# Bucket mixing on two row tiles of TensorE, a PSUM bank each, in an attention and mixture-of-experts layer on eight cores

## The chip, the cores and the metric

One Trainium2 chip, all 8 of its cores, one launch. Each core takes one half (1024 tokens) of one of the 4 batch entries. The metric is the device time in microseconds of the slowest core. The cores exchange nothing.

## The reference

A layer norm, then attention and a feed-forward block side by side, both added to the input. What bears on the change is the "sink" attention, 12 of the 16 heads: every 32-token bucket of a head attends to itself and to a mixture of all 64 buckets.

```python
xn = _layernorm(x)                       # x: (4, 2048, 256) f32, 64 buckets of 32 tokens
out = x + attn(xn) + ffn(xn)
# attn: 4 local heads (three neighbouring buckets), 12 sink heads (dh = 64):
feats = concatenate([bq.sum(2), bk.sum(2)], axis=-1)        # sums over a bucket's tokens
R = softmax(relu(einsum('bud,bdv->buv', feats, sort_w)))    # 64 x 64 gate of each head
bk_r = einsum('buv,bvtd->butd', R, bk)                      # each bucket's mix of all buckets
bv_r = einsum('buv,bvtd->butd', R, bv)
# keys and values of bucket u: concatenate([bk_r, bk]), concatenate([bv_r, bv])
# ffn: 2 shared experts (hidden 512), 64 routed experts (hidden 64), top 8, softmax weights
```

## The kernel before

The kernel mixes the normed rows first and projects afterwards: keys of the mix are (R xn) W. Heads go in pairs p. Pairs 0 and 1 are local, pairs 2 to 7 (`SINKS`) are sinks. One list, `SCHEDULE`, sets the order of all steps, and every engine walks through it and does its own part of each step; so the list's order is each engine's order. The 8 PSUM banks are given out in rotation to the steps in `BANKED`, in the list's order; a step waits (`wait_free`) until the step that had its bank 8 banked steps earlier has been evicted.

**Mixing.** `rows_x` holds all 2048 normed rows of the batch entry with buckets on the partitions: a partition is one half (16 tokens) of one bucket, so 64 buckets x 2 halves = 128 partitions, and `rows_x[:, t, :]` is the t-th row of every half. It is filled by 16 DMAs (`regroup`, from SP, which is SyncE's queue), one for each 128-token tile. For a pair, `gate` (32 own buckets x 2 heads x 2 x 64 buckets x 2) holds R with zeros between, and 4 transposes (`turn_gate`, step "rt") turn it into `rt` (128 partitions x 2 heads x 2 halves x 32 own buckets): a row for half r of bucket v has R in the columns of half r, and zeros in those of the other half. The step ("mix", p, g, c) multiplies 4 of the 16 row tiles, for the half c of the model dimension: stationary `rows_x[:, t, c::2]` (128 x 128, f32), moving all 128 columns of `rt`, and fills a bank (128 x 512). There are 4 groups g and 2 values of c for each pair, 48 mix steps in all. ScalarE (ACT) copies the bank to `mixed_h` rounded to fp32r, VectorE (DVE) writes the rest to `mixed_l`. Both hold two groups by turns. ("sorted", p, g) then projects the group to keys and values by matmuls in three fp32r passes (`project`, L556 to L558, 128 x 256) and waits for both parts of the mix (`wait_evicted`).

An f32 matmul of the program is two matmul records in the trace, each with its weight load (LDWEIGHTS, engine "PEld"); an fp32r matmul and a transpose are one. So the 192 mix matmuls are 384 records.

**Around it.** In a sink pair the mix steps stand between the transposes of the probabilities of the pair before ("pt"), its outputs ("pv", 64-column matmuls in which the two heads use the two halves of TensorE's columns) and the bucket features of the next pair ("feat", also 64 columns; "logit", 32 columns; "rt", 32 rows). For pairs 3 to 7 the order is q, pt 0, mix (0,0), pt 1, mix (0,1), pv 0, pv 1, mix (1,0), mix (1,1), sorted 0, pv 2, feat, mix (2,0), mix (2,1), logit, sorted 1, pv 3, mix (3,0), mix (3,1), op 0, sorted 2, op 1, op 2, rt, sorted 3. For pair 2, whose predecessor is local, mix (1,0) and mix (1,1) have pt 2 and pv 0 between them.

**The residual.** `xb` holds the core's own 1024 raw rows. POOL (GpSimd) writes `acc` = `xb` + the output bias (`seed`, L511) early on; each pair adds its output product to `acc` (`add_out`). `xb` is reused for the transposed probabilities of the local pairs, which waits for `seeded`.

**Start.** SP issues, in order: the parts of x, the constants, the weights of pair 1, the sort weights of pair 2, the 8 regroups of the own tiles, the weights of pair 2, the 8 regroups of the other tiles, then sort weights and weights of the later pairs. The first mix waits for all regroups (`rows_in`).

Of the kernel before, what the change touches and what calls it, by code (L numbers as in the profile page):

```python
# [17 lines left out]
F32 = mybir.dt.float32  # L18
# [5 lines left out]
P = 128  # L24
# [21 lines left out]
ROW_TILES = W // 2  # L46
HALVES_A_TILE = P // ROW_TILES

# [31 lines left out]
def schedule():  # L80
# [14 lines left out]
    for p in SINKS:  # L95
# [92 lines left out]
def program(nc, a, out):  # L188
    with ExitStack() as ctx:
        def sb(name, shape, dt=F32):  # L190
            return ctx.enter_context(nc.sbuf_tensor(name, shape, dt))

        def sem(name):
            return ctx.enter_context(nc.semaphore(name))
# [93 lines left out]
        gh, gw = (x[:, 0, 0:2 * FT].rearrange("p (n t) -> p n t", t=FT) for x in (wh, wl))  # L288

        x_in = [sem(f"x_in{k}") for k in range(len(X_PARTS))]  # L290
        ident_in = sem("ident_in")
# [95 lines left out]
        def wait_normed(eng, *tiles):  # L387

            for i in tiles:
# [4 lines left out]
                else:  # L394
                    eng.wait_ge(norm_odd_others, (i - OWN_TILES) // 2 + 1)

        def half(s):
            return slice(s * DH, (s + 1) * DH)
# [32 lines left out]
        def _(sp):  # L431
# [64 lines left out]
        def _(pool):  # L496
# [9 lines left out]
            def seed():  # L506

                pool.wait_ge(consts_in, 16)
                for k in range(OWN_PARTS):
                    pool.wait_ge(x_in[k], 16)  # L510
                nc.gpsimd.tensor_tensor(acc[:], xb[:, 0:OWN_TILES], bout.unsqueeze(1).to_broadcast([P, OWN_TILES, D]), ALU.add  # L511
                                        ).then_inc(seeded, 1)
# [39 lines left out]
        def _(pe):  # L552
# [15 lines left out]
            def xt(t2):  # L568
                wait_free("xt", t2)
                tiles = range(2 * t2, min(2 * t2 + 2, OWN_TILES + 1))  # L570
                wait_normed(pe, *tiles)
                for j, tile in enumerate(tiles):
                    for c in range(DC):
                        last = pe.transpose(psum("xt", t2)[:, c * D + j * P:c * D + (j + 1) * P], normed_tile(tile)[:, c::DC], ident)
                full(last, "xt", t2)
# [48 lines left out]
            def sorted_kv(p, g):  # L624

                wait_free("sorted", p, g)

                wait_evicted(pe, "mix", p, g, DC - 1)
                n = (nth["sorted", p, g] - 1) % 2
# [103 lines left out]
            def turn_gate(p):  # L733
                wait_free("rt", p)
                pe.wait_ge(gate_step, GATE_STEPS * nth["gate", p])
                for s in range(2):
                    for h in range(2):
                        at = (2 * s + h) * OWN_B
                        last = pe.transpose(psum("rt", p)[:, at:at + OWN_B], gate[:, s, h].rearrange("u v d -> u (v d)"),
                                            ident[0:OWN_B, 0:OWN_B])  # L740
                full(last, "rt", p)
# [73 lines left out]
        def _(act):  # L815
# [51 lines left out]

            def mix(p, g, c):

                n = nth["mix", p, g, c] - 1  # L870
                wait_full(act, "mix", p, g, c)
                before = n // DC - 2
# [98 lines left out]
        def _(dve):  # L971
# [45 lines left out]

            def mix(p, g, c):

                n = nth["mix", p, g, c] - 1  # L1020
                dve.wait_ge(mixed_hi, n + 1)
                to, hi = (x[:, n // DC % 2, c, :] for x in (mixed_l, mixed_h))
                nc.vector.tensor_tensor(to, psum("mix", p, g, c), hi.bitcast(F32), ALU.subtract).then_inc(*free_of(("mix", p, g, c)))  # L1023

# [67 lines left out]
            def gates(p):  # L1092
# [12 lines left out]
                for d in range(2):  # L1105
                    last = nc.vector.tensor_tensor(gate[:, :, d, :, d], gl[:], ginv[:].unsqueeze(2).to_broadcast(wide), ALU.mult)
                last.then_inc(gate_step, 1)

            def turn_gate(p):
                wait_full(dve, "rt", p)  # L1110
                nc.vector.tensor_copy(rt[:].rearrange("p s h u -> p (s h u)"), psum("rt", p)[:, 0:4 * OWN_B]
                                      ).then_inc(*free_of(("rt", p)))
# [91 lines left out]
            for s in range(2):  # L1204
                rows = slice(s * DH, (s + 1) * DH)
                nc.vector.memset(sw[rows, :, 1 - s, :], 0.0)
            nc.vector.memset(gate[:], 0.0).then_inc(sort_zeroed, 1)
            does = dict(stats=statistics, norm=norm, xt=xt, prepare=prepare, sums=sums, max=less_max, inv=inverse_sum, pv=outputs,
# [8 lines left out]

INPUTS = dict(x=(T, D), consts=(P, C_ALL), pair_w=(PAIRS, P, PAIR_W), sort=(len(SINKS), P, 2 * BUCKETS), block_w=(BLOCKS, P, BLOCK_W))

# [70 lines left out]
```

## Time and profile before

| | before |
|---|---|
| runs | 524.51, 525.61 and 579.97 us; median 525.61 us |
| the profiled execution | 524.3 us, its span on the slowest core 522.6 us |
| spans of the 8 cores in it | 521.3 to 522.6 us |
| TensorE clock granted, mean of a core | 0.988 to 0.993 of full speed |
| 80 to 280 us | sink pairs (with the mix) |
| 280 us to the end | feed-forward block |

The spans of all cores are within 1.3 us, so one core can be read for all. A row of a group of instructions gives their number, the busy time (overlapping records counted once), the mean length of one, and the idle time of the engine ahead of them with what ended it. Records of matmuls overlap: what one costs in a stream is the distance from start to start, not its length.

### The profile page before, as it was taken

How to read it: one execution, taken by the hardware profiler on the slowest of the kernel's cores; microseconds unless marked ns; L12 is line 12 of the kernel's file. 1: busy time of each engine (PE TensorE's matmuls, PEld its weight loads, DVE VectorE, ACT ScalarE, POOL GpSimd, SP SyncE). 2: the span in 40 equal slices, each digit the busy share in tenths (PEclk: the TensorE clock that was granted, in tenths of full speed). 3: DMA queues.
4: the chain of work that ended last, by engine and by line, in shares of the span. 5: the costliest groups of instructions: out<-in, count | busy, mean ns of one | idle time of the engine just before them, and what ended most of it. 6: DMA issues, size and time to landing. Idle time of an engine off the chain costs nothing.

```text
span 522.6 us, 10988 instructions; the slowest of 8 cores (521.3 to 522.6 us)
## 1 busy us (share of the span) xinstructions
PE 498.1 (95%) x3554; PEld 423.3 (81%) x3554; DVE 360.5 (69%) x645; ACT 283.7 (54%) x512; POOL 112.0 (21%) x102
## 2 busy tenths in 40 slices
PE   4959989999999999999999999999999999999995
PEld 4757878979989899899898888888777777777784
DVE  4595677786867867858576232677777777777774
ACT  3616546456575564564758646554545545454552
POOL 4241415003040040220105011211221121122100
PEclk9969999999999999999999999999999999999999
DMA  8540060100101001200002011111111112111002
GB/s 238 136 84 0 15 75 2 47 2 4 45 2 48 2 1 47 82 1 3 1 3 82 21 31 52 40 57 47 40 43 59 41 41 56 46 41 41 0 2 80
DMA packets 14374, 21.66 MB, mean 41 GB/s; under 512 B 2800, under 2 KB 8048, under 8 KB 14320
## 3 DMA queue, kind: packets, MB, share of 16 engines
q1 hardware_dynamic: 14032, 20.38, 14.9%
q10 hardware_dynamic: 288, 0.59, 0.5%
q8 instruction: 31, 0.51, 0.4%
q14 instruction: 23, 0.19, 0.1%
HBM read 17.82 MB, written 1.05 MB: 36 GB/s over the span
## 4 chain that ended last, share of the span: by engine, by line
PE 60%; DVE 21%; issue 8%; ACT 7%; DMA 1%; DVEq 1%; ACTq 0%; POOL 0%; SPq 0%; POOLq 0%
PE ps L556 13%; PE ps L558 12%; PE ps L557 12%; PE ps L620 9%; DVE shared L1182 8%; DVE shared L1173 4%; PE ps L696 4%; ACT shared L941 3%; ACT mixed_h L932 2%; PE ps L648 2%; PE ps L673 2%; DVE wl L1188 2%; DMA xb<-in_x 1%; PE ps L681 1%; DVE pr L1056 1%
## 5 line engine op out<-in xcount | busy, mean ns | idle before, releaser
L952 ACT ACTIVATE wh<-shared 128x512 fp32r<-128x512 f32 x80 | 50.6, 633 | 96.5 <-DVE shared L1182 87.1
L1188 DVE TENSOR_TENSOR wl<-shared,wh 128x512 fp32r<-128x512 f32 x80 | 54.7, 683 | 61.4 <-ACT wh L952 61.4
L541 POOL TENSOR_TENSOR mixed_l<-work,mixed_h 128x512 fp32r<-128x512 f32 x40 | 51.9, 1299 | 186.3 <-ACT mixed_h L932 186.3
L1182 DVE TENSOR_TENSOR shared<-shared 128x512 f32<-128x512 f32 x64 | 60.2, 941 | 14.8 <-ACT shared L941 14.6
L556 PE MATMUL ps<-wh,mixed_h 128*128 128x512 f32 x160 | 64.5, 403 | 1.8 <-DVE wl L1188 1.5
L556 PE MATMUL ps<-xh,mixed_h 128*128 128x512 f32 x160 | 62.8, 393 | 0.0
L558 PE MATMUL ps<-wh,mixed_l 128*128 128x512 f32 x160 | 62.5, 391 | 0.0
L557 PE MATMUL ps<-wl,mixed_h 128*128 128x512 f32 x160 | 62.3, 390 | 0.0
L558 PE MATMUL ps<-xh,mixed_l 128*128 128x512 f32 x160 | 62.3, 390 | 0.0
L557 PE MATMUL ps<-xl,mixed_h 128*128 128x512 f32 x160 | 62.3, 389 | 0.0
L941 ACT ACTIVATE shared<-ps,consts 128x512 f32<-128x512 f32 x80 | 54.0, 675 | 11.3 <-PE ps L558 10.8
L846 ACT ACTIVATE kv<-ps 64x256 f32<-64x256 f32 (+1 forms) x72 | 39.6, 620 | 37.7 <-PE ps L558 37.7
L536 POOL TENSOR_TENSOR pr<-pr,rinv 128x512 f32<-128x512 f32 x20 | 20.8, 1042 | 176.1 <-DVE rinv L1067 176.1
L1008 DVE COPY kv<-ps 64x256 f32<-64x256 f32 (+1 forms) x72 | 44.8, 641 | 14.9 <-ACT kv L846 8.9
L620 PE MATMUL ps<-rt,rows_x 128*128 128x128 f32 x384 | 52.2, 286 | 0.0
L1023 DVE TENSOR_TENSOR mixed_l<-ps,mixed_h 128x512 fp32r<-128x512 f32 x48 | 32.1, 685 | 24.1 <-ACT mixed_h L875 24.1
L620 PEld LDWEIGHTS ps<-rt,rows_x 128*128 128x128 f32 x384 | 47.7, 196 | 1.2
L556 PEld LDWEIGHTS ps<-wh,mixed_h 128*128 128x128 f32 x160 | 30.0, 187 | 17.5 <-issue 12.1
L1173 DVE STREAM_SHUFFLE shared<-cwq 128x1024 f32<-128x1024 f32 x32 | 42.2, 1319 | 0.0
L556 PE MATMUL ps<-xh,wh 128*128 128x512 f32 x96 | 38.9, 405 | 0.6 <-DVE xl L999 0.5
L558 PE MATMUL ps<-xh,wl 128*128 128x512 f32 x96 | 37.6, 391 | 0.0
L557 PE MATMUL ps<-xl,wh 128*128 128x512 f32 x96 | 37.5, 391 | 0.0
(152 smaller groups left out, 981.6 us busy)
## 6 DMA issues: line engine op xcount, KB each, us to landing
work<-in_block_w SPq DMA_DIRECT2D x40, 256.0 KB, 2.6
wst<-in_pair_w SPq DMA_DIRECT2D x7, 512.0 KB, 3.8
others<-in_x SPq DMA_DIRECT2D x2, 512.0 KB, 12.8
rows_x<-shared SPq DMA_DIRECT2D x8, 128.0 KB
rows_x<-others SPq DMA_DIRECT2D x8, 128.0 KB
out<-acc SPq DMA_DIRECT2D x4, 256.0 KB, 2.4
consts<-in_consts SPq DMA_DIRECT2D x1, 566.0 KB, 10.1
xb<-in_x SPq DMA_DIRECT2D x2, 256.0 KB, 5.5
```

The lines of the kernel that those rows point to most:

```text
L541: nc.gpsimd.tensor_tensor(ffn_l[:, k % SLOTS, :], stage[:, k % SLOTS, :], ffn_h[:, k % SLOTS, :].bitcast(F32), ALU.subtract).then_inc(bloc ...
L556: pe.matmul(outp, ah, bh, start=start, stop=False)
L557: pe.matmul(outp, ah, bl, start=False, stop=False)
L558: return pe.matmul(outp, al, bh, start=False, stop=stop)
L620: last = pe.matmul(psum("mix", p, g, c)[:, j * P:(j + 1) * P], rows_x[:, GROUP * g + j, c::DC], rt[:].rearrange("p s r u -> p (s r u)"), s ...
L846: last = nc.scalar.activation(to, src, ACT.Copy)
L941: nc.scalar.activation(hid[:, n % 2, :], psum("h", k, t), ACT.Silu, bias=bias[:, k:k + 1]).then_inc(*free_of(("h", k, t)))
L952: nc.scalar.activation(gh[:, n % 2, :], hid[:, n % 2, :], ACT.Copy).then_inc(g_hi, 1)
L1008: last = nc.vector.tensor_copy(to, src)
L1173: nc.vector.stream_shuffle(cwb[:, r % 2, :], cwq[:], [r] * (E // 2)).then_inc(cwb_ready, 1)
L1182: nc.vector.tensor_tensor(src, src, cwb[:, r % 2, t * FT:(t + 1) * FT], ALU.mult).then_inc(hid_scaled, 1)
L1188: nc.vector.tensor_tensor(gw[:, n % 2, :], hid[:, n % 2, :], gh[:, n % 2, :].bitcast(F32), ALU.subtract).then_inc(g_ready, 1)
```

## The change

Each half of the buckets gets its own 64 partitions. `rows_x` is laid out by half: partitions 0 to 63 are the first halves of the 64 buckets, 64 to 127 the second halves. `rt` becomes 128 x 64 (2 heads x 32 own buckets), the same R for both halves, with no zeros. A mix matmul of the program takes 64 partitions (`rows_x[half(r)]`, 64 x 128 stationary) and 64 moving columns; for each former matmul there are now two, r = 0 and r = 1, issued one after the other, on the upper and lower 64 rows of the array, and each writes its own bank. ("mix", p, g, r) is now a half r instead of a half c of the model dimension, and both banks of a group are filled together: the step for r = 0 issues all 16 matmuls and that for r = 1 none on TensorE. In `SCHEDULE` the two steps of a group therefore stand side by side. ACT and DVE evict each bank with an interleaved output (16 runs of 32 elements), so that `mixed_h` and `mixed_l` look as before. `turn_gate` has 2 transposes instead of 4, the copy to `rt` is half as wide, `gate` has no zeros to be set.

The host lays out each 128-row tile of x by half; the transposes of x ("xt") write PSUM in runs of 16 to restore the order of tokens. `regroup` takes two DMAs a tile (64 partitions to 4) instead of one (128 to 8): 32 instead of 16. `xb` is no longer in the order of `acc`, so the own rows come in a second time, by a transfer of their own (`in_own`, 1 MB, straight into `acc`), and `seed` adds the bias in place.

```diff
@@ schedule(), units == 4 (pair 2)
-                  ("mix", p, 0, 0), ("pt", prev, 0), ("mix", p, 0, 1), ("pt", prev, 1), ("mix", p, 1, 0), ("pt", prev, 2),
-                  ("pv", prev, 0), ("mix", p, 1, 1), ("pt", prev, 3), ("pv", prev, 1)]
+                  ("mix", p, 0, 0), ("mix", p, 0, 1), ("pt", prev, 0), ("pt", prev, 1), ("mix", p, 1, 0), ("mix", p, 1, 1), ("pt", prev, 2),
+                  ("pv", prev, 0), ("pt", prev, 3), ("pv", prev, 1)]
@@ schedule(), else (pairs 3 to 7)
-                  ("kv", p, 1, 0), ("kv", p, 1, 1), ("q", p, 0), ("pt", prev, 0), ("mix", p, 0, 0), ("pt", prev, 1), ("mix", p, 0, 1),
+                  ("kv", p, 1, 0), ("kv", p, 1, 1), ("q", p, 0), ("pt", prev, 0), ("mix", p, 0, 0), ("mix", p, 0, 1), ("pt", prev, 1),
@@ tensors
-        gate = sb("gate", [OWN_B, 2, 2, BUCKETS, 2])
-        rt = sb("rt", [P, 2, 2, OWN_B])
+        gate = sb("gate", [OWN_B, 2, 2, BUCKETS])
+        rt = sb("rt", [P, 2, OWN_B])
@@ sync
-                rows = slice(i * HALVES_A_TILE, (i + 1) * HALVES_A_TILE)
-                sp.dma_start(rows_x[rows], normed_tile(i)).then_inc(rows_in, 16)
+                for r in range(2):
+                    at = r * BUCKETS + i * BUCKETS_A_TILE
+                    sp.dma_start(rows_x[at:at + BUCKETS_A_TILE], normed_tile(i)[half(r)]).then_inc(rows_in, 16)
...
             load_sort(LOCAL_PAIRS)
+            sp.dma_start(acc[:], a["own"].rearrange("(n p) d -> p n d", p=P)).then_inc(own_in, 16)
             for i in range(OWN_TILES):
                 regroup(i)
@@ gpsimd, seed()
-                nc.gpsimd.tensor_tensor(acc[:], xb[:, 0:OWN_TILES], bout.unsqueeze(1).to_broadcast([P, OWN_TILES, D]), ALU.add
+                pool.wait_ge(own_in, 16)
+                nc.gpsimd.tensor_tensor(acc[:], acc[:], bout.unsqueeze(1).to_broadcast([P, OWN_TILES, D]), ALU.add
@@ tensor
-            def mix(p, g, c):
-
-                wait_free("mix", p, g, c)
-                if (g, c) == (0, 0):
+            def mix(p, g, r):
+
+                if r == 1:
+                    return
+                for r in range(2):
+                    wait_free("mix", p, g, r)
+                if g == 0:
                     wait_evicted(pe, "rt", p)
-                    pe.wait_ge(rows_in, 16 * TILES)
-                for j in range(GROUP):
-                    last = pe.matmul(psum("mix", p, g, c)[:, j * P:(j + 1) * P], rows_x[:, GROUP * g + j, c::DC],
-                                     rt[:].rearrange("p s r u -> p (s r u)"), start=True, stop=True)
-                full(last, "mix", p, g, c)
+                    pe.wait_ge(rows_in, 2 * 16 * TILES)
+                to = [psum("mix", p, g, r).rearrange("p (c t x) -> p c t x", c=DC, t=GROUP) for r in range(2)]
+                for c in range(DC):
+                    for j in range(GROUP):
+                        last = [pe.matmul(to[r][:, c, j], rows_x[half(r), GROUP * g + j, c::DC], rt[half(r)], start=True, stop=True)
+                                for r in range(2)]
+                for r in range(2):
+                    full(last[r], "mix", p, g, r)
@@ scalar, mix()
-                nc.scalar.activation(mixed_h[:, n // DC % 2, c, :], psum("mix", p, g, c), ACT.Copy).then_inc(mixed_hi, 1)
+                nc.scalar.activation(mixed_rows(mixed_h, n // 2 % 2, r), mix_bank(p, g, r), ACT.Copy).then_inc(mixed_hi, 1)
```

TensorE's order in pairs 3 to 7, from the first transposes of the probabilities to the first projection of the mix (`L681` are the transposes, `L620` the mix, `L696` the outputs, `L556` the first pass of the projection; sizes are output partitions x columns, of matmuls of the program). Before:

```order
L681 MATMUL ps<-consts,pr 128x128 x4
L620 MATMUL ps<-rt,rows_x 128x128 x4
L681 MATMUL ps<-consts,pr 128x128 x4
L620 MATMUL ps<-rt,rows_x 128x128 x4
L696 MATMUL ps<-ptz,v 64x64 x16
L620 MATMUL ps<-rt,rows_x 128x128 x8
L556 MATMUL ps<-mixed_h,wh 128x256
```

The same place after the change (`L699` transposes, `L636` mix, `L714` outputs, `L566` projection):

```order
L699 MATMUL ps<-consts,pr 128x128 x4
L636 MATMUL ps<-rt,rows_x 128x64 x16
L699 MATMUL ps<-consts,pr 128x128 x4
L714 MATMUL ps<-ptz,v 64x64 x16
L636 MATMUL ps<-rt,rows_x 128x64 x16
L566 MATMUL ps<-mixed_h,wh 128x256
```

The first group's two halves have come together ahead of the second set of transposes, and a group is 16 matmuls of half the width instead of 8.

SP's order at the start, before:

```order
L450 DMA wst<-in_pair_w 128x1024
L458 DMA sw<-in_sort 64x2x64 x2
L441 DMA rows_x<-shared 8x16x256 x8
L450 DMA wst<-in_pair_w 128x1024
L441 DMA rows_x<-others 8x16x256 x8
L458 DMA sw<-in_sort 64x2x64 x2
```

And after:

```order
L460 DMA wst<-in_pair_w 128x1024
L468 DMA sw<-in_sort 64x2x64 x2
L487 DMA acc<-in_own 128x8x256
L451 DMA rows_x<-shared 4x16x256 x16
L460 DMA wst<-in_pair_w 128x1024
L451 DMA rows_x<-others 4x16x256 x16
L468 DMA sw<-in_sort 64x2x64 x2
```

The transfer of the own rows stands ahead of all regroups, and each regroup has become two.

## Rows read from the trace of the kernel before

**Rows 1.** The page: span, and busy time of TensorE and its weight loads.

```profile
span 522.6 us, 10988 instructions; the slowest of 8 cores (521.3 to 522.6 us)
PE 498.1 (95%) x3554; PEld 423.3 (81%) x3554; DVE 360.5 (69%) x645; ACT 283.7 (54%) x512; POOL 112.0 (21%) x102
```

**Rows 2.** Stretches: us, each engine's busy time (instructions), PE clock, DMA share, GB/s.

```profile
10.00:16.00 6.00, 4.08 (x26) 3.56 (x26) 5.10 (x20) 2.54 (x7) 1.80 (x1) 1.00 0.94 299
106.00:280.00 174.00, 173.53 (x1791) 157.66 (x1788) 128.38 (x259) 104.48 (x201) 30.63 (x32) 1.00 0.07 21
```

**Rows 3.** Groups by line, TensorE: the mix's matmuls and weight loads (busy, mean ns).

```profile
L620 PE MATMUL ps<-rt,rows_x 128*128 128x128 f32 x384 | 52.2, 286 | 0.0
L620 PEld LDWEIGHTS ps<-rt,rows_x 128*128 128x128 f32 x384 | 47.7, 196 | 1.2
```

**Rows 4.** Chain of waits, 186 to 200 us: start, time to its successor, what, count.

```profile
187.94 0.44 PE ps L681 x4
188.38 0.94 PE ps L620 x8
189.32 1.08 PE ps L696 x32
190.40 2.08 PE ps L620 x16
...
194.00 0.61 PE ps L696 x16
194.61 0.44 PE ps L720 x16
...
197.69 0.32 PE ps L556
198.00 0.12 PE ps L557
```

**Rows 5.** Timeline of TensorE: 64 moving columns behind full weight loads (two of 12).

```profile
26.07 0.28 PE L558 MATMUL ps<-halo_h,wl 128*128 128x64 f32 x1
...
27.08 0.28 PE L558 MATMUL ps<-halo_h,wl 128*128 128x64 f32 x1
```

**Rows 6.** Groups of weight loads by form (rows*columns; mean ns behind the bar).

```profile
L696 PEld LDWEIGHTS ps<-ptz,v 128*64 128x64 f32 x384 | 12.6, 137 | 2.6 <-issue 0.7
L681 PEld LDWEIGHTS ps<-consts,pr 128*128 128x128 f32 x80 | 9.3, 141 | 3.5 <-issue 2.6
L739 PEld LDWEIGHTS ps<-consts,gate 32*128 32x128 f32 x24 | 1.9, 137 | 1.1 <-issue 0.4
```

**Rows 7.** Timeline of TensorE: start us, us, line; the four transposes of a gate.

```profile
205.51 0.43 PE L739 MATMUL ps<-consts,gate 32*128 32x32 f32 x4
```

**Rows 8.** Timeline around pair 2's mixing, DVE and TensorE; idle time before in brackets.

```profile
82.28 0.69 DVE L1008 COPY kv<-ps 64x512 f32<-64x512 f32 x1
...
85.06 0.69 PE L696 MATMUL ps<-xb,v 128*64 128x64 f32 x16 [0.85 <-DVE kv L1008]
```

**Rows 9.** Groups of ACT: evictions of the mix, and a copy in runs of 32.

```profile
L875 ACT ACTIVATE mixed_h<-ps 128x512 fp32r<-128x512 f32 x48 | 28.1, 595 | 11.4 <-PE ps L620 11.1
L883 ACT ACTIVATE qz<-ps 64x512 f32<-64x512 f32 x32 | 18.9, 591 | 8.5 <-PE ps L558 8.3
```

**Rows 10.** One line's instructions: DVE's part of the mix, ns min/median/max.

```profile
L1023 DVE TENSOR_TENSOR mixed_l<-ps,mixed_h x48: 668/690/694, 84.7 to 270.4; 128x512 fp32r<-128x512 f32 x48
```

**Rows 11.** Timeline: SP's issues, the seed on POOL, TensorE's first scores and first mix.

```profile
9.72 9.26 SPq L441 DMA_DIRECT2D rows_x<-shared  x8
...
27.84 4.49 POOL L511 TENSOR_TENSOR acc<-xb,consts 128x2048 f32<-128x2048 f32 x1
...
33.50 0.77 PE L660 MATMUL ps<-lmask,identr 128*128 128x512 f32 x1 [5.65 <-DVE b2l L1038]
...
62.24 2.74 SPq L441 DMA_DIRECT2D rows_x<-others  x4
...
79.80 1.09 PE L620 MATMUL ps<-rt,rows_x 128*128 128x128 f32 x8
```

More of the change, by code:

```diff
@@ L46 @@
 ROW_TILES = W // 2
-HALVES_A_TILE = P // ROW_TILES
+BUCKETS_A_TILE = P // W
 GROUP = 4
@@ L395, in wait_normed, with mixed_rows, mix_bank @@
                     eng.wait_ge(norm_odd_others, (i - OWN_TILES) // 2 + 1)
+        def mixed_rows(x, n, r):
+            return x[:, n].rearrange("p c (y r u) -> p r (c y) u", r=2, u=OWN_B)[:, r]
+        def mix_bank(p, g, r):
+            return psum("mix", p, g, r).rearrange("p (y u) -> p y u", u=OWN_B)
         def half(s):
@@ L573, in xt @@
                     for c in range(DC):
-                        last = pe.transpose(psum("xt", t2)[:, c * D + j * P:c * D + (j + 1) * P], normed_tile(tile)[:, c::DC], ident)
+                        to = psum("xt", t2)[:, c * D + j * P:c * D + (j + 1) * P].rearrange("p (b r t) -> p r b t", r=2, t=ROW_TILES)
+                        last = pe.transpose(to, normed_tile(tile)[:, c::DC], ident)
                 full(last, "xt", t2)
@@ L611, in halo @@
                 full(last, "halo", p)
-            def mix(p, g, c):
-                wait_free("mix", p, g, c)
-                if (g, c) == (0, 0):
-                    wait_evicted(pe, "rt", p)
-                    pe.wait_ge(rows_in, 16 * TILES)
-                for j in range(GROUP):
-                    last = pe.matmul(psum("mix", p, g, c)[:, j * P:(j + 1) * P], rows_x[:, GROUP * g + j, c::DC],
-                                     rt[:].rearrange("p s r u -> p (s r u)"), start=True, stop=True)
-                full(last, "mix", p, g, c)
+            def mix(p, g, r):
[4 more added lines that the diff above has]
+                if g == 0:
+                    wait_evicted(pe, "rt", p)
+                    pe.wait_ge(rows_in, 2 * 16 * TILES)
[6 more added lines that the diff above has]
+                    full(last[r], "mix", p, g, r)
             def sorted_kv(p, g):
                 wait_free("sorted", p, g)
-                wait_evicted(pe, "mix", p, g, DC - 1)
+                wait_evicted(pe, "mix", p, g, 0)
+                wait_evicted(pe, "mix", p, g, 1)
                 n = (nth["sorted", p, g] - 1) % 2
@@ L736, in turn_gate @@
                 for s in range(2):
[L737 to L740, printed above, removed]
+                    last = pe.transpose(psum("rt", p)[:, s * OWN_B:(s + 1) * OWN_B], gate[:, s].rearrange("u r v -> u (r v)"),
+                                        ident[0:OWN_B, 0:OWN_B])
                 full(last, "rt", p)
@@ L866, in sorted_kv, with mix @@
                 lower_rows("sorted", p, g)
[L868 to L872, printed above, removed]
+            def mix(p, g, r):
+                n = nth["mix", p, g, r] - 1
+                wait_full(act, "mix", p, g, r)
+                before = n // 2 - 2
                 if before >= 0:
                     wait_full(act, "sorted", LOCAL_PAIRS + before // GROUPS, before % GROUPS)
-                nc.scalar.activation(mixed_h[:, n // DC % 2, c, :], psum("mix", p, g, c), ACT.Copy).then_inc(mixed_hi, 1)
+                nc.scalar.activation(mixed_rows(mixed_h, n // 2 % 2, r), mix_bank(p, g, r), ACT.Copy).then_inc(mixed_hi, 1)
             def queries(p, i):
@@ L1016, in sorted_kv, with mix @@
                 upper_rows("sorted", p, g)
-            def mix(p, g, c):
-                n = nth["mix", p, g, c] - 1
+            def mix(p, g, r):
+                n = nth["mix", p, g, r] - 1
                 dve.wait_ge(mixed_hi, n + 1)
-                to, hi = (x[:, n // DC % 2, c, :] for x in (mixed_l, mixed_h))
-                nc.vector.tensor_tensor(to, psum("mix", p, g, c), hi.bitcast(F32), ALU.subtract).then_inc(*free_of(("mix", p, g, c)))
+                to, hi = (mixed_rows(x, n // 2 % 2, r) for x in (mixed_l, mixed_h))
+                nc.vector.tensor_tensor(to, mix_bank(p, g, r), hi.bitcast(F32), ALU.subtract).then_inc(*free_of(("mix", p, g, r)))
             def prepare():
@@ L1105, in gates @@
                 for d in range(2):
-                    last = nc.vector.tensor_tensor(gate[:, :, d, :, d], gl[:], ginv[:].unsqueeze(2).to_broadcast(wide), ALU.mult)
+                    last = nc.vector.tensor_tensor(gate[:, :, d, :], gl[:], ginv[:].unsqueeze(2).to_broadcast(wide), ALU.mult)
                 last.then_inc(gate_step, 1)
@@ L1205, in _ @@
                 rows = slice(s * DH, (s + 1) * DH)
-                nc.vector.memset(sw[rows, :, 1 - s, :], 0.0)
-            nc.vector.memset(gate[:], 0.0).then_inc(sort_zeroed, 1)
+                last = nc.vector.memset(sw[rows, :, 1 - s, :], 0.0)
+            last.then_inc(sort_zeroed, 1)
             does = dict(stats=statistics, norm=norm, xt=xt, prepare=prepare, sums=sums, max=less_max, inv=inverse_sum, pv=outputs,
@@ L1215, in _ @@
                     does[step[0]](*step[1:])
-INPUTS = dict(x=(T, D), consts=(P, C_ALL), pair_w=(PAIRS, P, PAIR_W), sort=(len(SINKS), P, 2 * BUCKETS), block_w=(BLOCKS, P, BLOCK_W))
+INPUTS = dict(own=(OWN, D), x=(T, D), consts=(P, C_ALL), pair_w=(PAIRS, P, PAIR_W), sort=(len(SINKS), P, 2 * BUCKETS), block_w=(BLOCKS, P, BLOCK_W))
 def build_program():
@@ L1282 @@
         maps.append({
-            "in_x": np.ascontiguousarray(x[b].reshape(BUCKETS, W, D)[order].reshape(T, D)),
+            "in_own": np.ascontiguousarray(x[b].reshape(BUCKETS, W, D)[order[:OWN_B]].reshape(OWN, D)),
+            "in_x": np.ascontiguousarray(x[b].reshape(BUCKETS, W, D)[order].reshape(TILES, BUCKETS_A_TILE, 2, ROW_TILES, D).transpose(0, 2, 1, 3, 4)
+                                         .reshape(T, D)),
             "in_consts": np.ascontiguousarray(np.concatenate([np.eye(P, dtype=np.float32), window_masks(half), *fixed], axis=1)),
```

5 lines of the change are left out of this document (2 added, 3 removed).

## The prediction

> **What bounds the kernel now.** I read the page first: TensorE is busy for 498.1 of 522.6 us [rows 1]. The stretches say where that is strict: from 106 to 280 us, which holds the mixes of pairs 3 to 7, it is busy for 173.53 of 174 us [rows 2]. So in the sink pairs nothing is waited for, and the time is that of TensorE's own stream. The groups by line give the mix 52.2 us in 384 records [rows 3]. Their mean of 286 ns is a length with overlap, no cost. What a record costs is in the chain of waits: 8 records of the mix take 0.94 us, 117.5 ns each, when they follow other 128-row, 128-column work, and 16 take 2.08 us when they follow the 64-column outputs [rows 4]. 16 x 0.1175 is 1.88, so that change of array mode cost 0.20 us. A group of the mix (16 records) is thus 1.88 us plus the changes around it, and there are 24 groups (6 pairs x 4): 45 us.
>
> **Which half of a record sets the 117.5 ns.** The change halves the moving columns but not the columns of the stationary operand, so this decides everything. The row nearest to the new matmuls is the halo projection: 64 moving columns behind full 128-column weights. Its records start at 26.07 and 27.08 us with eight between, nine steps in 1.01 us, 112 ns each [rows 5]. That is 5 ns less than with 128 moving columns. A 128-column weight load therefore takes about 112 ns whatever moves behind it. The mix's loads step through `rows_x` by 2 elements and last 196 ns, so 117.5 may be their own floor. Fewer moving columns alone bring nearly nothing.
>
> Does a load get shorter with fewer rows? The transposes of the gate have 32 rows and 128 columns and their loads last 137 ns; transposes with 128 rows, 141 ns [rows 6]. Rows do not matter. (The 64-column f32 loads of the outputs also last 137 ns, against 196 for 128 columns: columns do.)
>
> Do two loads run side by side? After the change there are 32 records a group, each with a full-width load. For column halves the trace shows it: 16 records of the features, two alternating halves of 64 columns, take 0.44 us, 27.5 ns each [rows 4], well under what one after another of such loads could do if a 128-column one takes 112 ns (64 columns: 56). For row halves no row of this trace shows it. From both sides:
> - side by side: 16 pairs x 0.112 to 0.1175 = 1.79 to 1.88 us a group, against 1.88 now: -2.2 to 0 us over 24 groups. I take 0.115, -1.0 us.
> - one after another: 32 x 0.112 to 0.1175 = 3.58 to 3.76 us: +1.70 to +1.88 a group, +41 to +45 us.
>
> I take side by side, since the column halves, the nearest case of two tiles, overlap fully. The Trainium skill's page "TensorE: Matmul & The Clock Gate" (The mechanism) states that weight loads overlap other work when the row group differs. By that rule the sum is the first line; if it held only for matmuls and not for two loads, it would be the second. No row here tells them apart.
>
> **Changes of mode.** The mix was 128 x 128 like its neighbours; now it is 64 rows, a mode of its own. By TensorE's order each of pairs 3 to 6 gains four changes: transposes to mix (0), mix (0) to transposes, mix (1) to sorted 0, mix (3) to op 0. Pairs 2 and 7 gain five (pair 2: in and out of mix (0) and of mix (1), mix (3) to op 0; pair 7: the four, and mix (2) to sorted 1, which has no logit between). The others stand beside 64- or 32-column work and were changes before. 4 x 4 + 2 x 5 = 26. Price: into 128-column loads 0.20 us as above, again 0.32 - 0.12 = 0.20 for the first pass after logit and 32-column loads; into the 64-column outputs 32 records take 1.08 us where 16 without a hidden start take 0.61 - so 0.47 for 16 more, 0.94 for 32, 0.14 for the entry [rows 4]. The new ones all lead to or from 128-column loads, so 0.20: 26 x 0.20 = +5.2 us. Bounds: 0.10 (nothing but the drain) and 0.35 (both ends dearer), +2.6 to +9.1.
>
> **Smaller terms.** The gate's transposes fall from 24 to 12. Four take 0.43 us with the last one's tail [rows 7]; (0.43 - 0.22)/3 = 0.07 each, so -0.8 us. In pair 2 TensorE idles 0.85 us ahead of the first outputs, for a bank that DVE frees late with a key copy [rows 8]. With the new order those outputs stand one bank later in the rotation; but mix (1) now wants two banks at once about 82.6 us, and the second is freed by the copy that ends at 82.97 [rows 8]. 0.85 becomes about 0.4: -0.4 us (0 to -0.85).
>
> **What costs nothing, and its cover.** Both banks of a group now fill together, so the first eviction starts a microsecond later and the last `mixed_l` comes 0.60 + 0.60 + 0.69 us after the matmuls instead of 0.60 + 0.69 [rows 9, 10]. Each group is a whole group ahead of its projection: behind mix (1), 2 us long, stands sorted 0, which needs mix (0). Behind mix (3) stand op 0 and sorted 2, which needs mix (2). Without that cover it would be 0.6 x 24 = 14 us. Writing in runs of 32 is what `qz` does, at 591 ns against 595 [rows 9]. The own rows, 1 MB, are issued by about 10 us behind the rest; the transfers then run at 299 GB/s [rows 2], so they add 3.5 us and land near 20 us, ahead of the seed at 27.84 [rows 11]. The 16 new regroup issues cost about 0.68 us each (2.74/4). Eight of them fall behind the last norms: SP issues those tiles from 62.24 to 64.98 now, then to 67.7. Landing some 3 us later, they are in by 71, and the first mix starts at 79.80 [rows 11]; 9 us of cover.
>
> **Sum.** -1.0 + 5.2 - 0.8 - 0.4 = +3.0 us, against the profiled execution's 524.3: 527.3. The two lower runs shown are 524.5 and 525.6, on the mean 0.8 above it: 528. With the bounds: -2.2 + 2.6 - 0.8 - 0.85 = -1.3 and 0 + 9.1 - 0.8 + 0 = +8.3, so 524 to 533; widened to 519.5 to 537 for a load that gains 10 ns more and an entry that costs half a microsecond.
>
> **Rivals.**
> 1. *Loads of the two row halves go one after another* (slower). Place: the 32 records of each group. Price: +41 to +45 us, with the rest +45: 566 to 573. For it: nothing here shows two row halves at once, and both halves' loads are 128 columns wide, so they want the same columns. Against it: the column halves overlap. It decides once a pair costs over 0.117 + 0.31 us/16, that is 137 ns, where the sum passes 2%. Chance 0.15; a partial overlap (150 to 200 ns a pair, +12 to +35 us) adds 0.03.
> 2. *The group really halves* (faster): 32 records at the 27.5 ns of the features [rows 4], 0.88 us instead of 1.88: -24 us, with the other terms 505. "TensorEngine Tiling (Array Packing)" of the Trainium skill (Theoretical Speedup) promises up to 2x for a contraction of 64; by that the mix's 45 us would be 22.5 and the time some 506. It needs a half-height 128-column load to take half the time, against [rows 6]. Chance 0.03.
> 3. *The new transfers are late.* If the own rows landed after 27.84 us, the seed would move back. DVE's constants, which end 5.65 us after TensorE began to wait for them and run beside the seed [rows 11], might then even end up to 4.5 us earlier: about 523. If regroups landed after 79.8, each microsecond late would be one lost. Chance 0.04; all within 2%.
>
> **Numbers.** My forecast (side by side, mode changes paid) 0.75. A measurement of this kernel can tell some 2% from no change, 514.9 to 536.1. Slower over 2%: 0.15 + 0.03 and a little of my case's upper end, 0.18. Faster: 0.03. Within: 0.79. The range 519.5 to 537 holds the forecast and rival 3, 0.79.
>
> **What would show it.** The mix's matmuls become 768 records, 32 a group, their starts in near-pairs 115 ns apart, 1.84 us a group in the chain; busy time about 50 us, and more gaps of 0.2 us at their edges. TensorE still has no idle time in the sink pairs. With rival 1 the starts stand singly 112 ns apart and a group takes 3.6 us; with rival 2 it takes 0.9. The seed stays at 27.8 us and the first mix within a microsecond of 79.8. What would make the forecast wrong is the one thing that no row shows, two weight loads of different row halves at a time.

## The result, and the profile after

The changed kernel takes 527.02 us (median of 7 runs, 526.47 to 527.24) against 525.51 us for the kernel before on the same chips; the ratio is 1.0035, with a 95% interval of 1.0023 to 1.0046. It is a third of a per cent slower. Single runs near 580 us, as one of the three shown of the kernel before, are left out of the ratios. The profiled span is 525.5 us.

The page of the changed kernel, span and engines (as [rows 1]):

```profile
span 525.5 us, 11770 instructions; the slowest of 8 cores (523.2 to 525.5 us)
PE 502.5 (96%) x3926; PEld 425.1 (81%) x3926; DVE 359.4 (68%) x644; ACT 282.5 (54%) x512; POOL 111.7 (21%) x102
```

The mix in the groups by line of the changed kernel, as [rows 3]; then the fuller answer for this one line, with the shortest, median and longest record in ns and the first and last start in us; then the same answer for the kernel before:

```profile
L636 PE MATMUL ps<-rt,rows_x 64*128 64x64 f32 x768 | 50.4, 281 | 0.1
L636 PEld LDWEIGHTS ps<-rt,rows_x 64*128 64x128 f32 x768 | 47.2, 193 | 2.5 <-issue 1.5
```

```profile
L636 PEld LDWEIGHTS ps<-rt,rows_x x768: 190/193/193, 80.8 to 272.0; 64*128 64x128 f32 x192
L636 PE MATMUL ps<-rt,rows_x x768: 277/278/330, 80.8 to 272.0; 64*128 64x64 f32 x192
```

```profile
L620 PE MATMUL ps<-rt,rows_x x384: 270/281/387, 79.8 to 269.3; 128*128 128x128 f32 x192
```

Twice the records, in the same busy time. A load with 64 rows lasts 193 ns where one with 128 lasted 196: rows do not shorten it. From the first to the last start the mix now spans 272.0 - 80.8 = 191.2 us, before 269.3 - 79.8 = 189.5. The first start differs from core to core by up to 2 us in either kernel, so this difference of starts is the finer measure for the sink pairs, and I use it below.

The chain of waits over the stretch of [rows 4], changed kernel (start, time to the successor, what, count):

```profile
188.16 0.44 PE ps L699 x4
188.60 2.03 PE ps L636 x32
190.63 0.59 PE ps L699 x4
191.22 1.08 PE ps L714 x32
192.30 2.03 PE ps L636 x32
194.33 0.32 PE ps L566
194.65 0.12 PE ps L567
...
196.57 0.44 PE ps L738 x16
197.01 2.03 PE ps L636 x32
```

A group's 32 records take 2.03 us wherever they stand. Taken apart by starts, 0.15 of it is the way into the mode and 1.88 the stream, 117.5 ns for a pair of row halves: exactly what 16 records cost before. The way out shows at the neighbours: the transposes behind a group take 0.59 instead of 0.44 us (0.15), the first projection 0.32 instead of 0.12 (0.20). Behind the 64-column outputs a group before took 2.08 [rows 4] and takes 2.03 now, so where there had been a change of mode already (the way from 64-column work into the mix), it became 0.05 cheaper. (A "mode" is the shape in which TensorE's array is used: all 128 rows and 128 columns, halves of the columns, or halves of the rows.)

The transfers, SP's timeline and the own rows' landing (changed kernel):

```profile
63.20 4.82 SPq L451 DMA_DIRECT2D rows_x<-others  x8
```

```profile
acc<-in_own SPq DMA_DIRECT2D x1, 1024.0 KB, 11.3
```

The last regroups are issued by 68.0 us, 12.8 us ahead of the first mix at 80.8. The own rows are issued at 9.97 and land 11.3 us later, at 21.3; the seed starts at 28.5.

### The profile page after: what moved, and what is told of

The parts are those of the page before. It is cut to its first block, busy times and chain, and to the rows that moved or that the text cites. A ratio compares the mean times of both kernels' runs of the same rounds, so it can differ in the third digit from the quotient of the medians.

```text
span 525.5 us, 11770 instructions; the slowest of 8 cores (523.2 to 525.5 us)
## 1 busy us (share of the span) xinstructions
PE 502.5 (96%) x3926; PEld 425.1 (81%) x3926; DVE 359.4 (68%) x644; ACT 282.5 (54%) x512; POOL 111.7 (21%) x102
## 4 chain that ended last, share of the span: by engine, by line
PE 86%; DVE 7%; issue 3%; ACT 2%; DMA 1%; DVEq 0%; POOL 0%; ACTq 0%; SPq 0%; POOLq 0%
PE ps L566 22%; PE ps L568 20%; PE ps L567 20%; PE ps L636 9%; PE ps L714 4%; PE ps L666 2%; PE ps L691 2%; PE ps L699 2%; DMA xb<-in_x 1%; PE ps L681 1%; DVE rw L1049 1%; PE ps L747 1%; DVE kv L1024 1%; DVE pr L1072 1%; PE ps L738 1%
## 5 line engine op out<-in xcount | busy, mean ns | idle before, releaser
L566 PE MATMUL ps<-wh,mixed_h 128*128 128x512 f32 x160 | 64.5, 403 | 1.4 <-DVE wl L1204 1.2
L566 PE MATMUL ps<-xh,mixed_h 128*128 128x512 f32 x160 | 62.8, 393 | 0.0
L636 PE MATMUL ps<-rt,rows_x 64*128 64x64 f32 x768 | 50.4, 281 | 0.1
L1039 DVE TENSOR_TENSOR mixed_l<-ps,mixed_h 128x512 fp32r<-128x512 f32 x48 | 30.8, 683 | 27.5 <-ACT mixed_h L891 27.5
L636 PEld LDWEIGHTS ps<-rt,rows_x 64*128 64x128 f32 x768 | 47.2, 193 | 2.5 <-issue 1.5
L566 PEld LDWEIGHTS ps<-wh,mixed_h 128*128 128x128 f32 x160 | 30.0, 187 | 17.3 <-issue 12.0
L566 PE MATMUL ps<-xh,wh 128*128 128x512 f32 x96 | 39.3, 409 | 0.1
## 6 DMA issues: line engine op xcount, KB each, us to landing
acc<-in_own SPq DMA_DIRECT2D x1, 1024.0 KB, 11.3
```

The source lines that it names most:

```text
L566: pe.matmul(outp, ah, bh, start=start, stop=False)
L636: last = [pe.matmul(to[r][:, c, j], rows_x[half(r), GROUP * g + j, c::DC], rt[half(r)], start=True, stop=True) for r in range(2)]
```

## The experiments

All runs are on 8 cores, each beside the kernel before on the same chip. Where no interval is given, the time is that of a single run.

### Do the loads of two row halves run side by side?

The two halves of a group in sequence instead of in turn:

```diff
-                for c in range(DC):
-                    for j in range(GROUP):
-                        last = [pe.matmul(to[r][:, c, j], ..., rt[half(r)], start=True, stop=True) for r in range(2)]
+                for r in range(2):
+                    for c in range(DC):
+                        for j in range(GROUP):
+                            last[r] = pe.matmul(to[r][:, c, j], ..., rt[half(r)], start=True, stop=True)
```

> The changed kernel, but a group's 16 mix matmuls run all those of the upper row half first and then all of the lower (bank 0, then bank 1); nothing is left out. Theory: a weight load of 128 columns takes 117.5 ns whatever its rows, and two of them run side by side only because neighbouring matmuls use different row halves. Then 32 records go one after another: 32 x 0.1175 = 3.76 us a group instead of 1.88, 24 x 1.88 = +45 us, about 572 us. Rival: loads never run side by side, a 64-row load simply takes half as long (59 ns). Then the order of the halves does not matter: 1.88 us a group and 527 us.

Measured: 622.56 us, against 525.58. Three groups in the chain of waits, and three stretches of this kernel (the number ahead of the last two is the clock, 1.00 is 2.4 GHz and 0.50 is 1.2 GHz):

```profile
80.92 3.50 PE ps L638 x32
...
85.99 6.22 PE ps L638 x32
...
186.50 3.79 PE ps L638 x32
```

```profile
186.00:190.00 4.00, 4.00 (x41) 3.88 (x38) 1.17 (x3) 1.33 (x3) 0.00 (x0) 0.86 0.02 4
194.00:198.00 4.00, 4.00 (x48) 3.96 (x44) 1.81 (x4) 1.05 (x3) 0.00 (x0) 0.92 0.02 4
198.00:202.00 4.00, 4.00 (x18) 3.29 (x17) 0.90 (x3) 0.60 (x1) 0.00 (x0) 0.50 0.17 28
```

At full clock a group takes 3.50 us, as the first one here does. The 3.79 lies close to the 3.76 that was expected, but by luck: a fifth of that group ran at 1.2 GHz. Within one row half the records start 117.5 ns apart, so a 64-row load costs a full 117.5 ns by itself. Only where the lower half follows the upper do steps of 57 to 61 ns appear: there the last loads of one half overlap the first of the other, and that is what a group saves against 3.76. Both show the same thing: loads of one row half go one after another, and in the changed kernel two run in the time of one because neighbouring matmuls use different row halves. The rival (a load of half the rows takes half the time) is out, as the order of halves would not matter to it.

But 24 x (3.50 - 2.03) is 35 us, and the time is 95.5 above the changed kernel's. The rest is the clock, which neither theory had priced: with TensorE busy in the whole of each stretch, it is granted 1.2 GHz for long stretches in and behind these groups (0.50 from 198 to 202 us, which are mostly projections). The cores' mean clock is 0.879 to 0.912, against 0.987 to 0.992 in the changed kernel, whose sink pairs run at 1.00. A group wholly at 1.2 GHz takes 6.22 us, 213 ns a record instead of 117.5. An estimate from that: the slowest core's mean of 0.879 over 620.7 us is 150 us at half clock (the trace has no level but these two), 140 more than in the changed kernel, and 140 x (1 - 117.5/213) is 63 us. 35 + 63 = 98 us accounts for the slowest core's 95.

### What sets 117.5 ns: moving columns, stationary columns, or the step?

Three runs: twice the moving columns, half the stationary columns, and neighbouring stationary columns.

```diff
-                                     ... rows_x[half(r), GROUP * g + j, c::DC], rt[half(r)] (128 x 64)
+ e_moving128                         ... rt[half(r)] (128 x 64 twice, 128 columns)
+ e_cols64                            ... rows_x[half(r), GROUP * g + j, c:P:DC]
+ e_contig                            ... rows_x[half(r), GROUP * g + j, c * P:(c + 1) * P]
```

> The changed kernel with the moving operand of each mix matmul doubled to 128 columns (the gate twice; the outputs overlap in the bank, so the mix is not that of the reference). Theory: the weight load sets the pace of a pair of row halves (117.5 ns), and 128 moving columns fit under it: 1.88 us a group, 527 us, no change beyond 1 us. Rival: the moving columns set it, or those of the two halves share one path: then a pair takes up to twice as long, 3.76 us a group, about 572 us; a partial share lies between.

> The changed kernel with 64 instead of 128 stationary columns in each mix matmul: half of the mix (the second 64 of each 128 model columns) is left out, its place is zero, and the evictions take 64 partitions. Theory: the columns of the load set the pace, so a pair takes about 59 ns and a group 0.94 us instead of 1.88: 24 x 0.94 = -22.6 us, about 504.5 us. Rival: what sets the pace is the number of instructions, or the rows: 1.88 us a group, 527 us.

> The changed kernel with the stationary operand of the mix read as 128 neighbouring columns instead of every second one (the model dimension is split into halves instead of even and odd, so the mix does not fit the weights that follow). Theory: the step of 2 elements is what makes this load 5 ns longer than the 112 ns of the halo's loads: 1.79 us a group, 24 x 0.09 = -2.1 us, about 525 us. Rival: the 117.5 ns belong to f32 operands in general: 1.88 us a group, 527 us.

Measured: 528.24, 513.96 and 525.02 us, with the kernel before at 525.58. The mix's spans, and a group in the chain of waits, in the order e_moving128, e_cols64, e_contig:

```profile
L636 PE MATMUL ps<-rt,rows_x x768: 277/278/383, 80.0 to 272.5; 64*128 64x128 f32 x192
```

```profile
188.46 2.08 PE ps L636 x32
```

```profile
L638 PE MATMUL ps<-rt,rows_x x768: 220/220/271, 79.7 to 258.3; 64*64 64x64 f32 x192
```

```profile
193.65 1.11 PE ps L638 x32
```

```profile
L636 PE MATMUL ps<-rt,rows_x x768: 272/272/321, 81.5 to 270.4; 64*128 64x64 f32 x192
```

```profile
191.82 1.93 PE ps L636 x32
```

Twice the moving columns cost 0.05 us a group, at the entry only (24 x 0.05 = 1.2 us, and the time rose by 1.2). So the zeros in the moving operand, which the change takes out, had cost nothing. Half the stationary columns took 2.03 to 1.11 us. Neighbouring elements took it to 1.93: 0.10 us x 24 = 2.4, and the span fell from 191.2 to 270.4 - 81.5 = 188.9, by 2.3. The columns of the weight load set the pace, and the step of 2 is worth 6 ns of 117.5.

e_cols64 also says what the cover of the mix is worth. 24 x 0.92 = 22 us were saved in the groups, but the span fell only from 191.2 to 178.6, by 12.6; 9 us came back, most of them as waits that the changed kernel does not have in the sink pairs, such as these two of TensorE (who waited for whom; total, times, longest):

```profile
PE ps L749 <- DVE feat L1101: 2.9, 5, 0.7
PE ps L716 <- ACT ptz L925: 2.1, 4, 0.5
```

### The parts one at a time

e_order is the kernel before with the changed `SCHEDULE` alone. e_layout is the changed kernel with 128 x 128 mix matmuls:

```diff
                 for j in range(GROUP):
-                    (two matmuls, rows_x[half(r), ...] by rt[half(r)], a bank each)
+                    last = pe.matmul(psum("mix", p, g, c)[:, j * P:(j + 1) * P], rows_x[:, GROUP * g + j, c::DC],
+                                     rt[:].rearrange("p s r u -> p (s r u)"), start=True, stop=True)
...
+                for r in range(2):      # turn_gate: rt with zeros again, filled half by half
+                    last = nc.vector.tensor_copy(rt[half(r), :, r, :], psum("rt", p)[half(r), 0:2 * OWN_B]...)
```

> The kernel before with the changed order alone: the two mix steps of a group side by side, nothing else. Theory: outside pair 2 TensorE runs the same instructions without a wait in either order; in pair 2 its 0.85 us of waiting for a key copy mostly goes. So -0.4 to -0.8 us, about 525.0 us against 525.5, a ratio of 0.999. Rival: banks or evictions now come late somewhere in pairs 3 to 7 (0.2 us in each of 5 pairs would be +1 us), 526.5 us, a ratio of 1.002.

> The changed kernel without the row tiles: rows by half, own transfer, 32 regroups, 2 gate transposes and the new order are kept, but a mix matmul takes all 128 partitions and 128 columns with zeros again (as before, by model half). Theory: the row tiles cost their changes of mode and nothing else (net about +3.5 us, by the starts of records in both traces); without them -0.8 us for the transposes and -0.7 for pair 2 remain against the kernel before: 524.0 us, a ratio of 0.997. Rival: the transfers or the layout cost something too (the chain through the start), then 525.5 us or more, a ratio of 1.000 or above.

Measured: e_order 523.82 us, ratio 0.9975 (0.9966 to 0.9985). e_layout 523.71 us, ratio 0.9972 (0.9960 to 0.9984). First and last start of the mix, e_order and e_layout:

```profile
L620 PE MATMUL ps<-rt,rows_x x384: 270/281/387, 81.6 to 269.8; 128*128 128x128 f32 x192
```

```profile
L631 PE MATMUL ps<-rt,rows_x x384: 270/281/387, 80.1 to 268.6; 128*128 128x128 f32 x192
```

The order alone gives 189.5 - 188.2 = 1.3 us, more than the 0.4 to 0.8 expected. By the start of each pair's first mix in the two traces (medians of the cores), 0.55 us of it lie in pair 2, 0.38 in pair 3 and 0.09 in each later one. The traces show where. In pair 2 TensorE's wait for the key copy falls from 0.85 to 0.35 us, as forecast. In pair 3 its second transposes waited 0.18 us for POOL's probabilities, and no longer do. In pairs 4 to 7 DVE wrote the last `mixed_l` of group 0 only 0.11 us ahead of the first load of sorted 0, which came 0.1 us late for it; in the new order it is written 1.1 us ahead. These small waits had been taken for none. TensorE's waits for the key copy in pair 2 (total, times, longest), before and in e_order:

```profile
PE ps L696 <- DVE kv L1008: 0.8, 1, 0.8
```

```profile
PE ps L681 <- DVE kv L1008: 0.3, 1, 0.3
```

Going back from row tiles to full matmuls gives 191.2 - 188.5 = 2.7 us of span (to which the last group's way out, 0.2, has to be added, as it lies behind the last start), and the times agree: 527.02 - 523.71 = 3.3. So the row tiles by themselves cost 3 us, and the new order gave more than 1 of it back. Between e_order and e_layout, pairs 3 to 6 differ by 0.08 to 0.13 us each, 0.4 in all, which fits the two gate transposes fewer. But pair 2 is 0.7 us longer in e_layout (38.1 against 37.4 us): TensorE waits 0.6 us there for the key copy, as its timeline shows. Why the changed layout brings that wait back is open.

```profile
85.68 0.63 PE L693 MATMUL ps<-consts,pr 128*128 128x128 f32 x4 [0.59 <-DVE kv L1018]
```

The own transfer taken out of the changed kernel:

```diff
-            sp.dma_start(acc[:], a["own"].rearrange("(n p) d -> p n d", p=P)).then_inc(own_in, 16)
-                nc.gpsimd.tensor_tensor(acc[:], acc[:], bout...
+                nc.gpsimd.tensor_tensor(acc[:], xb[:, 0:OWN_TILES], bout...
```

> The changed kernel without the transfer of the own rows: the seed reads the rows loaded for the norm, as the kernel before (they are in the other order, so the residual goes to the wrong rows). Theory: the transfer lands before it is needed and is free: 527.0 us, within 0.3. Rival: it delays the start by filling the queues, then up to 1 us less, 526 us.

Measured: 526.51 us, ratio 1.0028 (1.0018 to 1.0038), against 1.0035 (1.0023 to 1.0046) with it. That is half a microsecond less, but the intervals overlap: it is not told from nothing, nor from the rival's 1 us.

### One change of mode fewer, and a miss

In the changed kernel, for pairs 3 to 7:

```diff
-                  ("q", p, 0), ("pt", prev, 0), ("mix", p, 0, 0), ("mix", p, 0, 1), ("pt", prev, 1),
+                  ("q", p, 0), ("pt", prev, 0), ("pt", prev, 1), ("mix", p, 0, 0), ("mix", p, 0, 1),
```

> The changed kernel with both sets of probability transposes ahead of the first mix group in pairs 3 to 7, so that mix (0) leads straight into the 64-column outputs: one change of mode fewer in each of 5 pairs. Theory: a change of mode costs 0.15 to 0.20 us, so -0.75 to -1.0 us against the changed kernel: about 526.1 us, a ratio to the kernel before of 1.001 to 1.002. Rival: the cost sits in the matmuls themselves and not at the edges, then 527.0 us as the changed kernel, a ratio of 1.0035.

Measured: 535.64 us, ratio 1.0204 (1.0190 to 1.0218), 8.6 us slower than the changed kernel instead of 0.9 faster. Neither the theory nor the rival. TensorE's timeline and two stretches:

```profile
115.94 0.63 PE L699 MATMUL ps<-consts,pr 128*128 128x128 f32 x4 [0.41 <-POOL pr L546]
117.69 0.63 PE L699 MATMUL ps<-consts,pr 128*128 128x128 f32 x4 [1.12 <-POOL pr L546]
```

```profile
116.00:120.00 4.00, 2.88 (x28) 2.50 (x30) 1.56 (x4) 3.18 (x6) 3.21 (x5) 0.84 0.01 4
124.00:128.00 4.00, 4.00 (x34) 3.88 (x33) 0.53 (x3) 0.80 (x2) 0.00 (x0) 0.50 0.00 0
```

The first mix group had been the cover for POOL's scaling of the second set of probabilities. Without it TensorE waits 1.1 us, and behind that wait it is granted 1.2 GHz for 10 to 20 us of pair 3 on every core of this trace, although it is busy all the time again (0.50 at 124 to 128 us). The clock is the larger part. From first mix to first mix, pair 2 is 1.7 us longer than in the changed kernel: 0.4 for the moved transposes, the rest for the waits. Pair 3 is 5.0 us longer on cores with 10.2 us at half clock and 9.5 on the one with 20.5, with 0.5 us of waiting in either. And the gap does not always bring the clock down: in 10 of the 32 spans (4 runs x 8 cores) the mean clock is 0.987 or more, and these spans are 525.4 to 527.4 us, some 1 to 3 above the changed kernel's middle one (524.7). The theory's price itself held: in pair 7, where nothing waits, the records from the first transposes to the outputs take 3.33 us instead of 3.48, 0.15 less.

### Versions that beat both

Two findings can be used. The step: the host hands over each row of x with the even columns first, so that the loads of the mix and of the transposes of x read neighbours; row tiles are left out (e_best). And the seed: TensorE waits 5.7 us at the start for constants whose cast on DVE lasts 4.5 us, beside POOL's seed [rows 11]. One wait puts the seed behind them (e_seed in the changed kernel, e_best_seed with both).

```diff
-                        last = pe.transpose(to, normed_tile(tile)[:, c::DC], ident)
+                        last = pe.transpose(to, normed_tile(tile)[:, c * P:(c + 1) * P], ident)
-                    last = pe.matmul(..., rows_x[:, GROUP * g + j, c::DC], ...)
+                    last = pe.matmul(..., rows_x[:, GROUP * g + j, c * P:(c + 1) * P], ...)
@@ seed
                 pool.wait_ge(own_in, 16)
+                pool.wait_ge(consts_ready, 1)
```

> The kernel without the row tiles (layout by half, own transfer, two gate transposes, new order) plus rows that the host hands over with the even model columns first and the odd ones behind, so that the weight loads of the mix and of the transposes of x read neighbouring elements; the result is the reference's. Theory: the step of 2 costs a load about 6 ns of 117.5, whatever the array mode, so 16 x 24 x 6 ns = -2.3 us against the same kernel with the step (523.7): about 521.5 us, a ratio of 0.993. Rival: with 128 moving columns the matmul and not the load sets 117.5 ns; then no gain, 523.7 us, a ratio of 0.997.

> The changed kernel with one more wait: the seed on POOL starts only when DVE has finished its constants. Theory: the 4.5 us by which DVE's casts stretch are the seed's doing (both use SBUF at once), and TensorE waits 5.65 us for them; with the seed behind them TensorE starts its scores about 4 us earlier, and -2 to -4 us remain, 523 to 525 us. Rival: the seed then holds up DVE's sums and the first softmax just as long, and nothing is gained: 527 us.

> Both of the two edits at once: no row tiles, neighbouring elements in the loads, and the seed behind DVE's constants; the result is the reference's. Theory: they add up, as they act in different stretches: 521.5 - 2 to 4, so 517.5 to 519.5 us, a ratio of 0.985 to 0.989. Rival: pair 2, where DVE and not TensorE is last, or the start takes part of it back: 521 us, 0.992.

Measured: e_best 522.2 us, ratio 0.9942 (0.9930 to 0.9955). e_seed 522.46 us, 0.9947 (0.9933 to 0.9960). e_best_seed 517.45 us, 0.9856 (0.9841 to 0.9871). The mix in e_best, in the chain:

```profile
186.23 1.79 PE ps L631 x16
```

112 ns a record instead of 117.5, now with 128 moving columns: the load, not the matmul, was the bound in the kernel before as well. DVE's cast of the router weights in the changed kernel, then the same cast, the seed and TensorE's first scores in e_seed:

```profile
28.52 4.54 DVE L1049 CAST rw<-consts 128x128 fp32r<-128x128 f32 x1
```

```profile
27.72 0.21 DVE L1050 CAST rw<-consts 128x128 fp32r<-128x128 f32 x1
...
28.79 2.28 DVE L1062 TENSOR_REDUCE xs<-xh 128x64 f32<-128x2048 f32 x1
29.01 4.54 POOL L522 TENSOR_TENSOR acc<-acc,consts 128x2048 f32<-128x2048 f32 x1 [1.29 <-DVE b2l L1055]
29.02 0.76 PE L679 MATMUL ps<-lmask,identr 128*128 128x512 f32 x1 [1.33 <-DVE b2l L1055]
```

The cast takes 0.21 us once the seed is not beside it, and the reductions that now run beside the seed take the same 2.28 us as ever. That is 4.6 us of the time (527.02 - 522.46), more than the theory's 2 to 4; the stretch at 1.2 GHz behind TensorE's wait has also become shorter (3.4 us on most cores, against 6.8 to 10.2). Both edits together add up. e_best gained 1.6 us on e_layout and not 2.3: pair 2 became only 0.1 us shorter, and TensorE waits 0.7 us for the key copy there.

## Why the prediction was right, and where its terms were off

**Forecast:** 528, range 519.5 to 537, no change within 2%. Measured: 527.02. Against the kernel before, +3.0 us was forecast; the ratio of 1.0035 is +1.8 (1.2 to 2.4), and the two profiled spans differ by 2.9.

**TensorE's stream sets the time.** Held from pair 3's first mix on: up to the last mix the kernel before has no wait over 0.2 us and the changed one a single one of 0.26, and each piece added came out in the time. It does not hold in pair 2, where TensorE also waits for DVE's key copy.

**A full-width load takes its time whatever moves behind it and whatever its rows.** Held, and is now shown from three sides: 193 ns with half the rows, 2.08 against 2.03 us a group with twice the moving columns, 1.11 with half the stationary ones. The forecast's own row for the columns was weak: it set 137 ns for 64 columns against 196 for 128, while the transposes' loads of 128 columns last 137 to 141 in the same [rows 6].

**Loads of two row halves run side by side.** This was the one step that no row of before could show, and I took it from the column halves. It held, and e_serial is the run that shows it. The Trainium skill's page "TensorE: Matmul & The Clock Gate" (The mechanism) has weight loads overlap matmuls in flight when the row group differs. These runs agree, and show it for two f32 loads as well: 2.03 us a group in the chain side by side, 3.50 at the same clock one half after the other. The Trainium skill's page "TensorEngine Tiling (Array Packing)" (Theoretical Speedup) gives up to 2x for a dimension of 64. It did not come here, since the stream of a group stayed at 1.88 us: what tiling halves here, the moving stream, was not the bound.

**The stream's term, -1.0 us.** Missed: it is 0. I had let the halo's 112 ns lower it halfway; the step of 2 keeps 117.5, as e_contig shows. The forecast had named that reason and then averaged over it.

**Changes of mode, +5.2 us.** Right in kind and in number, too dear in price. The 0.20 was read on ways from 64- and 32-column work into full-width loads; the measured ways are 0.15 into the row mode, 0.15 out to transposes and 0.20 out to projections. And I had costed the old changes at nothing though 17 of them also changed their kind, to one 0.05 cheaper. A pair like 3 to 6 gains 0.15 + 0.15 + 0.20 + 0.20 - 3 x 0.05 = 0.55, not 0.80; pair 7 gains 0.75. That is 4 x 0.55 + 0.75 = 2.95 us for pairs 3 to 7. Against e_layout these pairs are 2.8 us longer to the last start, and 0.2 lies behind it. Pair 2 adds nothing: its five changes, some 0.7 us, fall where e_layout waits for the key copy. The forecast's 5.2 counted them as time.

**Gate transposes, -0.8 us.** No run has this edit alone. e_layout against e_order gives 0.1 us a pair in pairs 3 to 6, some -0.6 for six pairs.

**Pair 2 and the order, -0.4 us.** Mis-sized: the order alone gives 1.3 us of span, more than half of it in pairs where I had expected none. In the changed kernel pair 2 itself is as long as before (38.0 us from first mix to first mix), and so it is in e_layout (38.1), which has no row tiles. So the changes of mode are not what used up the order's gain there.

**The sum.** By the starts of the mix: -1.3 us for the order, +0.3 for the layout (-0.4 in pairs 3 to 7, +0.7 in pair 2), +2.7 for the row tiles, together +1.7, close to the +1.8 of the ratio. The forecast's +3.0 came within 1.2 us partly by luck, as its misses went both ways: it was 2.2 too dear on the changes of mode, 1.0 too cheap on the stream, 0.9 short on the order's gain, and had no term for the layout's 0.7 in pair 2.

**What was to cost nothing.** The late evictions, the writing in runs of 32, the second transfer and the doubled regroups: TensorE shows one new wait in the changed kernel, 0.26 us for a key copy of DVE in pair 3; e_layout does not have it, so it came with the row tiles. The own rows landed at 21.3 (forecast near 20), the regroups were issued by 68.0 (67.7). e_noown leaves half a microsecond, give or take as much, open.

**Rivals.** Loads in sequence: made on purpose, a group costs 3.50 us at full clock, below the rival's 3.58 to 3.76, as loads overlap where the halves meet. Its total of +45 was short even so, since that order brings the clock down and costs 97. Halving: out. A late seed: the forecast named that the constants might end 4.5 us sooner if the seed moved back; it did not happen in the change, and made on purpose it gave 4.6.

## What to carry to other kernels

Ask which half of a matmul record is the bound before thinning the operand: with f32 operands of 128 columns each the weight load was the floor here, so zeros in the moving operand were free (128 moving columns behind each load cost 0.05 us a group more than 64), and what pays is fewer, narrower or unstrided loads. Row tiles overlapped their loads only where neighbouring matmuls used different halves, and each block of tiled work between full-width neighbours paid 0.30 to 0.35 us at its two edges. Before an order is changed to save such an edge, look up what the moved block covers: 0.15 us saved uncovered a wait of 1.1 us and, on most cores, 10 to 20 us at half clock. And an edge costs time only where the engine does not wait anyway, as pair 2 shows.

## What the runs showed of the hardware that was not expected

TensorE's clock fell with no idle time in its records: with one row half at work at a time (64 of 128 rows, 64 moving columns, busy in all of each stretch) it was granted 1.2 GHz in part of these groups and in the full-width projections behind them (0.50 from 198 to 202 us in e_serial), while the same matmuls in alternating halves kept 2.4 GHz. At 1.2 GHz a 128-column weight load of the mix sets a pace of 213 ns instead of 117.5. POOL's addition of two SBUF operands stretched a DVE cast from 0.21 to 4.54 us and left DVE's reductions at 2.28 us. And reading the stationary operand with a step of 2 f32 elements costs 117.5 instead of 112 ns a record, in row tiles and in full matmuls alike.
